# Sum by source of a graph network's second layer: ramps of VectorE's comparisons in PSUM, and 20 of 32 one-hot tiles on VectorE

**Profiler page.** The page is one execution under the profiler, slowest core; times in us unless marked ns, Lnnn a source line. Parts: engine busy times, 40 slices in busy tenths (PEclk is TensorE's granted clock), DMA queues, the critical chain, the costliest instruction groups (busy, mean ns, idle before and its releaser), DMA issues. The chain is left out here.

```text
span 15029.7 us, 342826 instructions
## 1 busy us (share of the span) xinstructions
PE 9816.7 (65%) x102876; PEld 7494.9 (50%) x102877; DVE 10076.5 (67%) x25598; ACT 6461.3 (43%) x12931; POOL 9137.3 (61%) x9803
## 2 busy tenths in 40 slices
PE   3988889999933444444444445568857566667777
PEld 3766666666621222222222245556646455566667
DVE  4222224444435888888888867767756799999996
ACT  0555554444411111111111168736668644456664
POOL 2777777777746777777777766625510044456664
PEclk9999999999965555555555566679965555599998
DMA  3444444444424333333333356524466588733332
GB/s 99 161 151 153 153 151 147 151 153 152 151 61 114 134 137 136 133 133 138 137 133 133 114 170 179 166 85 159 159 162 191 161 269 266 262 93 96 95 96 64
DMA packets 929546, 2177.77 MB, mean 145 GB/s; under 512 B 277078, under 2 KB 294454, under 8 KB 911823
## 3 DMA queue, kind: packets, MB, share of 16 engines
q1 hardware_dynamic: 494774, 1079.91, 24.1%
q0 software_dynamic: 313120, 595.86, 12.7%
q10 hardware_dynamic: 121592, 501.29, 8.7%
HBM read 1075.42 MB, written 1100.91 MB: 145 GB/s over the span
## 5 line engine op out<-in xcount | busy, mean ns | idle before, releaser
L654 POOL DMA_INDIRECT g0ring<-rows_dram,g0idx x3125 | 2985.5, 955 | 1232.4 <-issue 934.4
L1351 POOL DMA_INDIRECT records_dram<-e1rec,e1slot x3125 | 3044.0, 974 | 995.4 <-issue 932.0
L908 DVE SCALAR_TENSOR_TENSOR g0state<-g0state,g0flag,g0ring 128x48 f32<-128x48 f32 x3125 | 839.3, 269 | 1952.1 <-DMA g0ring<-rows_dram,g0idx 1870.8
L1306 PE MATMUL e1gp<-e1w,e1hidden 97*128 97x96 f32 x3126 | 785.8, 433 | 1807.1 <-DVEq L1411 1592.3
L1306 PEld LDWEIGHTS e1gp<-e1w,e1hidden 97*128 97x128 f32 x3126 | 695.5, 327 | 2437.1 <-issue 1956.8
L2176 PE MATMUL t3ps<-t3ring,t3hot 128*128 128x144 bf16 x17792 | 1209.9, 227 | 535.8 <-DVE t3hot L2190 535.8
L2190 DVE TENSOR_SCALAR t3hot<-r_iota,t3small 128x512 bf16<-128x512 bf16 x3892 | 1535.5, 462 | 19.7
L2129 POOL DMA_INDIRECT granules_dram<-g3rows,g3idx x556 | 539.4, 970 | 1627.3 <-DVE g3idx L2098 1601.8
L2244 POOL TENSOR_TENSOR acc<-acc,t3part 128x192 f32 x1668 | 1103.2, 661 | 638.9 <-ACT t3part L2220 432.9
L2176 PEld LDWEIGHTS t3ps<-t3ring,t3hot 128*128 128x128 bf16 x17792 | 1107.3, 98 | 638.3 <-DVE t3hot L2190 638.3
L1332 ACT ACTIVATE e1attrT<-e1tp 80x512 f32<-80x512 f32 x391 | 231.4, 592 | 2546.1 <-PE e1tp L1298 2546.1
(11 more groups left out here) (396 smaller groups left out, 26471.9 us busy)
## 6 DMA issues: line engine op xcount, KB each, us to landing
records_dram<-g0zero ACTq DMA_DIRECT2D x128, 1390.0 KB
s1ring<-records_dram SPq DMA_DIRECT2D x139, 1280.0 KB
granules_dram<-e1zero ACTq DMA_DIRECT2D x128, 1251.0 KB
t2ring<-granules_dram SPq DMA_DIRECT2D x556, 288.0 KB, 3.0
t3ring<-granules_dram SPq DMA_DIRECT2D x556, 288.0 KB, 2.8
g3codes<-dst_codes_dram SPq DMA_DIRECT2D x556, 256.0 KB
spread_dram<-g0zero ACTq DMA_DIRECT2D x130, 1012.5 KB
e1spread<-spread_dram SPq DMA_DIRECT2D x130, 972.0 KB
```

The source lines that it names most:

```text
L654: gp.indirect_dma_start(ring[:, s, b, :], None, d.rows0, bass.IndirectOffsetOnAxis(ap=idx[:, s, b:b + 1], axis=0)).then_inc(gathered[s], 16)
L908: v.scalar_tensor_tensor(state[:, s, b, :], prev, flag[:, s, b:b + 1], ring[:, s, b, 0:H], ALU.min, ALU.max).then_inc(dv, 1)
L1306: last = pe.matmul(gp_ps[q][:, m * 2 * H:(m + 1) * 2 * H], lhsT=hidden[:, q, m * P:(m + 1) * P], rhs=w2[:, :], start=True, stop=True)
L1351: gp.indirect_dma_start(d.records, bass.IndirectOffsetOnAxis(ap=slot[:, s, b:b + 1], axis=0), rec[:, s, b, :], None).then_inc(scattered[s] ...
```

**Old kernel.**

| | before |
|---|---|
| time, median of 3 runs | 15035.98 us (15028.67 to 15038.75) |
| the profiled execution's own time | 15031.34 us |
| its span | 15029.7 us |
| VectorE / ScalarE / GpSimd busy, whole span | 10076.5 / 6461.3 / 9137.3 us |
| in 8700 to 9700 us, inside this sum: VectorE / ScalarE / GpSimd / TensorE busy | 718.18 / 823.75 / 677.96 / 528.58 us |
| the same stretch: DMA share, GB/s | 0.60, 180 |

**Task.**

```python
h = jnp.maximum(_layernorm(x, axis=-1), 0.0)
x = x + _L1_gnn_ref(h, edge_index, edge_attr_40, edge_weight, node_type_119, node_vec, ...)

# in _L1_gnn_ref
cw = jnp.where(distances < CUTOFF, 0.5 * (jnp.cos(jnp.pi * distances / CUTOFF) + 1.0), 0.0)
mj = node_mult[dst]
msg = gate * h[dst] * (cw * mj)[:, None]
agg = jax.ops.segment_sum(msg, src, num_segments=N)
tot = jax.ops.segment_sum(mj, src, num_segments=N)
```

**Patch.** The two ramps (0 to 127, and 1 to 128) are copied once into a new PSUM tensor. VectorE's one-hot comparison and its four look-ups per turn read the ramp there; ScalarE still reads its ramp from SBUF. VectorE makes 20 tiles of a turn instead of 18, ScalarE 12 instead of 14.

```diff
@@ -1507,8 +1507,7 @@
     TURNS = NG // Q
     RS = SIDE_SETS
     NT = Q * G
-    NV = 18
-    HA = NT - NV
+    NV = 20
     SUM = H + 1
     with ExitStack() as ctx:
         sb = lambda n, s, t=F32: ctx.enter_context(nc.sbuf_tensor("s1" + n, s, t))
@@ -1520,7 +1519,7 @@
         didx = sb("didx", [P, RS, Q], I32)
         rank_i, rank, home, spare = sb("rank_i", [P, 3, NG + RS * Q], I32), sb("rank", [P, NG]), sb("home", [P, NG]), sb("spare", [P, RS * Q])
         parts = ring[:, :, :, 0:WM].bitcast(BF16)
-        banks = ctx.enter_context(nc.psum_tensor("s1ps", [P, RS, 512], F32))
+        banks, ramp = ctx.enter_context(nc.psum_tensor("s1ps", [P, RS, 512], F32)), ctx.enter_context(nc.psum_tensor("s1ramp", [P, 2, P], F32))
         landed = [sem(f"s1_landed{q}") for q in range(RS)]
         moved = [sem(f"s1_moved{q}") for q in range(RS)]
         (delta_in, it, summed, hot_v, abs_done, hot_a, taken, side_ready, side_w, dv, go) = (
@@ -1615,6 +1614,8 @@
             v.sem_inc(side_ready, RS)
             flat = acc[:, :, :].rearrange("p b f -> p (b f)")
             step(v.memset(acc[:, :, :], 0.0))
+            for k in range(2):
+                step(v.tensor_copy(ramp[:, k, :], (r.iota, r.iota1)[k][:, :]))
             v.wait_ge(it, 3)
             step(v.tensor_copy(rank[:, :], rank_i[:, 0, 0:NG]))
             step(v.tensor_copy(home[:, :], rank_i[:, 1, 0:NG]))
@@ -1624,7 +1625,7 @@
             def onehot(i, q, g):
                 v.wait_ge(landed[q], i * 16 + 16)
                 v.wait_ge(summed, g + 1)
-                v.tensor_tensor(hot[:, q, 0:NV, :], bc(r.iota1[:, :].unsqueeze(1), 1, NV), bc(ring[:, q, 0:NV, AT_SRC:AT_SRC + 1], 2, P),
+                v.tensor_tensor(hot[:, q, 0:NV, :], bc(ramp[:, 1:2, :], 1, NV), bc(ring[:, q, 0:NV, AT_SRC:AT_SRC + 1], 2, P),
                                 ALU.is_equal).then_inc(hot_v, 1)
 
             def place(i, q, g):
@@ -1634,7 +1635,7 @@
                 held = ring[:, q, :, AT_HELD].rearrange("p (g b) -> p g b", b=G)[:, :, 0]
                 offs = load_offsets(nc, v, r.src_sum, g * Q, Q, (NB - 1) * SUM)
                 for k in range(Q):
-                    step(v.scalar_tensor_tensor(scratch[:, :], r.iota[:, 0:NB], ring[:, q, k * G, AT_BLOCK:AT_BLOCK + 1], delta[:, bass.ds(offs[k] * 2, NB)],
+                    step(v.scalar_tensor_tensor(scratch[:, :], ramp[:, 0, 0:NB], ring[:, q, k * G, AT_BLOCK:AT_BLOCK + 1], delta[:, bass.ds(offs[k] * 2, NB)],
                                                 ALU.is_equal, ALU.mult, accum_out=at[:, 0, k:k + 1]))
 
                 step(v.tensor_tensor(at[:, 0, :], at[:, 0, :], home[:, groups], ALU.add))
```

**After the run.** New time over old: 1.0017, so close to no change.

The kernel became slower: 15063.33 us (median of 16 runs, 15055.95 to 15070.07) against 15037.56 us (16 runs, 15028.67 to 15043.62), a ratio of 1.0017 with a 95% interval of 1.0010 to 1.0025; about 26 us. The profiled execution's span went from 15029.7 to 15058.5 us.

What follows compares the result with a forecast made beforehand. The prediction took VectorE's own chain to bound the stage: 268 ns more per turn over 139 turns gives about 37 us, with nothing gained from ScalarE or PSUM. Likeliest 15072 us (15036 + 37), range 15020 to 15110.

Steps and rivals of the forecast that it cites:

- Who sets the turn: In the changed stage, VectorE's own chain bounds the turn of 7.49 us; ScalarE, idling 1.22 us for a load, has slack.
- The price of two tiles: VectorE's one-hot gets 256 more elements per partition: 268 ns more per turn, about 37 us over 139 turns.
- PSUM makes VectorE no faster: Ramps in PSUM should not speed VectorE up: 384 elements take 567 ns with a PSUM source, 566 without.
- the sum: Whole kernel: 15036 us plus 37 us for VectorE's two extra tiles, likeliest 15072 us.
- the band within 0.2%: Whole kernel's time stays within 0.2% of before; chance 0.3.
- The element rate: VectorE's one-hot costs 1.046 ns an element, from 2576 ns for 2304 elements and 567 ns for 384.
- A longer start with PSUM: Five VectorE instructions that now read PSUM could start later, adding some us; the two rows show none.
- The two copies at the start: Copying the ramps at the kernel's start costs under 1 us.
- GpSimd is held up by the one-hot, and it doesn't matter: GpSimd's side-table moves average 1296 ns, perhaps held up by the two-source one-hot; PSUM may free GpSimd, which is off the chain.
- The other side: Look-ups and one-hot each lose 0.1 us, five a turn: 70 us back, about 15003 us; faster by over 0.2%: chance 0.2.

**Why the prediction was right, and by how much its sum was off.**

**The main cause.** The sum over the graph's edges runs 139 turns, and each is as long as VectorE's own chain: one-hots, four look-ups, indices, four additions. Moving two one-hot tiles from ScalarE to VectorE lengthens that chain and shortens one that was waiting. With the two tiles moved and the ramps left in SBUF, the kernel took 1.0025 of the time of before (15090.64 against 15053.37 us on that chip) and the stage 36.7 us more. With the ramps moved to PSUM and the tiles left, it took 0.9997, and the stage 8.0 us less. The two halves add to 28.7 us, and the whole change measured 26.3 us in the stage and a ratio of 1.0017. Going the other way, to 16 tiles with the ramps in PSUM, the kernel took 0.9973.

**Who sets the turn: right.** The prediction said that VectorE's chain sets it and that ScalarE has slack. It read this from a turn in which VectorE had no long wait, while ScalarE idled 1.22 us for a load. After the change ScalarE's idle time for loads rose from 260.4 to 396.7 us, so the two tiles it gave away bought nothing. That ScalarE was the busier of the two in the stage (823.75 of 1000 us before, VectorE 718.18) was no sign that it set the pace: VectorE's short gaps between dependent operations belong to its chain.

**The price of two tiles: right.** It was worked out as 268 ns a turn from the slope between a two-tensor operation of 384 elements and the one-hot of 2304; with the ramps in SBUF the one-hot went from 2576 to 2844 ns, which is 268.

**PSUM makes VectorE no faster: the term that was mis-sized.** The prediction took the ramps' new place as worth nothing on VectorE and put +37 us down as the sum; 26.3 us were measured in the stage, 25.8 between the medians. With 18 tiles the ramps' place was worth 8.0 us in the stage, with 20 tiles 10.4 (1073.7 - 1063.3), which is what the sum was off by: 36.7 - 10.4 = 26.3. Three small things are seen in the traces:

- The one-hot's average lost 18 ns at 18 tiles, 2.5 us in all, and 20 ns at 20 tiles, 2.8 us: at 18 tiles with both sources in SBUF 94 of the 139 took 2.56 us and 45 took 2.60 to 2.63, and with the ramp in PSUM none took over 2559 ns.
- The look-ups lost 2 to 3 ns each, 1.0 and 1.2 us.
- The idle time ahead of the write of the side column fell from 26.3 to 21.4 us with the ramps in PSUM, at 18 and at 20 tiles alike, and stayed at 26.3 with the ramps in SBUF and 20 tiles: 4.9 us.

Together they make 8.4 us at 18 tiles, where 8.0 were measured, and 8.9 at 20, where it was 10.4. Why the last wait shortens is open. It does so in one turn of three only, the one behind the loop's branch (0.33 to 0.22 us), and GpSimd's nearest move had ended by then in the turn that was looked at. The kernels with ramps in PSUM also have two copies more ahead of the loop, and no run has these alone.

So the kernel came out slower, as forecast, but by 0.17% and not by the forecast 0.24%. That lies in the band within 0.2%, which had a chance of 0.3; slower by more than 0.2% had 0.5. The two tiles alone, which the sum did price, took 1.0025.

The element rate itself was read rightly. With a ramp in PSUM 256 elements more cost 2824 - 2558 = 266 ns, and with both sources in SBUF 268 ns. The Trainium skill says so too: the page "VectorE: DVE Perf Modes", section "The perf-mode tier table", has `tensor_tensor` at its slowest rate both for fp32 in SBUF and with an operand in PSUM; the traces agree.

**A longer start with PSUM: rightly left out.** The prediction named it as possible and put it at nothing. The five instructions a turn that read a ramp in PSUM last no longer: 2558 against 2559 ns (the usual one-hot) and 318 against 320 ns (the look-up). The two copies at the start, forecast at under 1 us, took 295 ns each. The Trainium skill's "VectorE: DVE Perf Modes", section "The TRN2 errata", gives VectorE a larger fixed term for a source in PSUM than for one in SBUF, 120 against 58 cycles; in this case's operations, which have one source in PSUM and one in SBUF, no such difference shows.

**GpSimd is held up by the one-hot, and it doesn't matter: right.** The prediction supposed that the one-hot with two sources in SBUF holds up GpSimd's moves, and that GpSimd is off the chain. The moves averaged 1296 ns with both sources of the one-hot in SBUF and 968 with one in PSUM; alone, the ramps' place moved them to 971, and 20 tiles with ramps in SBUF to 1363. The Trainium skill's "GPSIMD Engine Reference", section "Specifications", says that GpSimd shares its SBUF interfaces with VectorE and contends with its instructions that have two SBUF inputs; the traces agree. The time held goes with the one-hot's length: beyond the 971 ns of a free move, 556 moves lost (1296 - 971) x 556 = 181 us beside one-hots of 2576 ns and (1363 - 971) x 556 = 218 us beside those of 2844 ns, 37 us more, as much as the 139 one-hots themselves grew (139 x 0.268). The 182 us that GpSimd gained ended as idle time, since it waits for VectorE's indices.

**The other side** that the prediction named, a one-hot and look-ups each 0.1 us faster with one source less in SBUF, did not come: they gained 18 to 20 ns and 2 to 3 ns.

**What to carry to other kernels.**

When two engines share the making of one thing, move work to the one that waits for others; the smaller busy share does not tell which that is. Here VectorE was busy 72% of the stretch and ScalarE 82%, and VectorE set the turn, so two tiles moved to it cost 34 to 37 us and two moved away gave back 35 us. Run the halves of a change alone; a small gain, 8 us here, may lie hidden in a change that loses; the medians alone did not resolve it, the rows of the stage did. Freeing an engine off the chain shows in the profile as a much shorter mean, and then as idle time.

**What the runs showed that was not expected.**

A source in PSUM made VectorE's long two-source operation steady: of 139 one-hots of 18 tiles the shortest and the longest took 2557 and 2559 ns, where with both sources in SBUF the longest took 2632 ns. The 45 long ones (2.60 us or more) are just those at whose start, within 0.04 us, a move of GpSimd began too; 86 others started while a move was already running and took no longer than usual. With 20 tiles and the ramps in SBUF it is again 45. With the ramp in PSUM moves begin as close to a one-hot's start, and none is long. GpSimd gained far more. Its moves in the view of the side table's tile (shortest, median and longest in ns), before and after:

```profile
L1567 POOL DMA_INDIRECT side_dram<-s1side,s1didx x556: 963/969/3139, 8717.3 to 9760.4; - x186
```

```profile
L1566 POOL DMA_INDIRECT side_dram<-s1side,s1didx x556: 963/969/986, 8716.6 to 9786.5; - x186
```

The median is the same, 969 ns; the mean was 1296 only because 137 of the 556, about one a turn, took longer than 1100 ns, up to 3139; after the change none did. A mean alone would have read as a slower engine; shortest, median and longest show that some of its moves were stopped and the rest were not.
